# Normed rows on ScalarE, full convolution products first, and setup loads on another queue

**Trace summary.** The page is one execution under the profiler, slowest core; times in us unless marked ns, Lnnn a source line. Parts: engine busy times, 40 slices in busy tenths (PEclk is TensorE's granted clock), DMA queues, the critical chain, the costliest instruction groups (busy, mean ns, idle before and its releaser), DMA issues.

```text
span 1901.0 us, 41799 instructions
## 1 busy us (share of the span) xinstructions
PE 1805.7 (95%) x17146; PEld 1586.1 (83%) x17146; DVE 1110.4 (58%) x2955; ACT 743.6 (39%) x1508; POOL 425.5 (22%) x391
## 2 busy tenths in 40 slices
PE   4799999999999999878999999999999999999998
PEld 3688888888888888667888888888888888888887
DVE  2678888888888887655444434544444454445443
ACT  1445555555555555433332332323232323322232
POOL 3333333333333321111112111210220121112102
PEclk9899999999999999988999999999999999999999
DMA  3000000000000001111000000000000000000000
GB/s 96 7 7 19 18 18 18 18 19 18 19 18 18 19 13 46 57 52 55 1 23 23 23 2 23 23 6 19 23 23 2 23 23 24 1 23 23 1 23 23
DMA packets 29355, 42.39 MB, mean 22 GB/s; under 512 B 6000, under 2 KB 22768, under 8 KB 29168
## 3 DMA queue, kind: packets, MB, share of 16 engines
q1 hardware_dynamic: 23792, 33.49, 5.3%
q0 software_dynamic: 2048, 4.20, 0.8%
q10 hardware_dynamic: 3328, 2.04, 0.4%
HBM read 22.93 MB, written 16.78 MB: 21 GB/s over the span
## 4 chain that ended last, share of the span: by engine, by line
PE 77%; DVE 14%; DMA 3%; issue 3%; POOL 1%; SPq 1%; ACT 1%; DVEq 0%; POOLq 0%; ACTq 0%
PE ps L1416 11%; PE ps L1417 10%; PE ps L1418 10%; PE ps L1018 6%; DVE bxn L1281 4%; PE ps L815 4%; PE ps L1466 3%; PE ps L1482 3%; PE ps L946 3%; PE ps L962 3%; PE ps L896 3%; PE ps L816 3%; PE ps L817 3%; DMA h<-h_rows 3%; DVE bstats L1265 2%
## 5 line engine op out<-in xcount | busy, mean ns | idle before, releaser
L1255 POOL TENSOR_TENSOR hids_low<-hid,hids_high 128x512 fp32r<-128x512 f32 x96 | 123.7, 1294 | 752.8 <-ACT hids_high L1402 752.5
L515 POOL TENSOR_TENSOR rstd<-var,minus_half 128x4 f32<-128x4 f32 x80 | 83.4, 1042 | 401.0 <-DVE var L602 401.0
L673 DVE TENSOR_TENSOR att<-ps,causal 128x512 f32<-128x512 f32 x256 | 158.5, 681 | 14.7 <-PE ps L946 14.7
L754 ACT ACTIVATE xn<-x,shift,rstd 128x128 f32<-128x128 f32 x320 | 131.4, 486 | 79.0 <-DVE shift L607 79.0
L1416 PE MATMUL ps<-r_high,wq_high 128*128 128x256 f32 x512 | 147.3, 288 | 0.2 <-issue 0.2
L1418 PE MATMUL ps<-r_high,wq_low 128*128 128x256 f32 x512 | 144.7, 283 | 0.0
L1417 PE MATMUL ps<-r_low,wq_high 128*128 128x256 f32 x512 | 144.7, 283 | 0.0
L1402 ACT ACTIVATE hids_high<-hid 128x512 fp32r<-128x512 f32 x96 | 60.6, 631 | 187.1 <-PE ps L1418 114.4
L1018 PE MATMUL ps<-w_f,wide 128*128 128x128 f32 x1024 | 127.2, 278 | 0.0
L1018 PEld LDWEIGHTS ps<-w_f,wide 128*128 128x128 f32 x1024 | 120.6, 192 | 6.6 <-issue 5.0
L1318 DVE TENSOR_TENSOR m_low<-ps,m_high 128x512 fp32r<-128x512 f32 x32 | 22.1, 692 | 177.4 <-ACT m_high L1388 177.4
(11 more groups left out here) (350 smaller groups left out, 4909.4 us busy)
## 6 DMA issues: line engine op xcount, KB each, us to landing
h_rows<-h_out SPq DMA_DIRECT2D x16, 512.0 KB, 2.7
h<-h_rows SPq DMA_DIRECT2D x16, 512.0 KB, 3.6
out<-bxn SPq DMA_DIRECT2D x32, 256.0 KB, 2.3
taps<-in_filters ACTq DMA_DIRECT2D x1, 1024.0 KB
emb<-in_embed,idx POOLq DMA_INDIRECT x64
stage<-in_W_vT SPq DMA_DIRECT2D x2, 512.0 KB, 6.5
wk<-in_W_kT SPq DMA_DIRECT2D x1, 1024.0 KB, 4.9
wo<-in_W_oT SPq DMA_DIRECT2D x1, 1024.0 KB, 6.9
```

The lines of the kernel that those rows point to most:

```text
L515: pool.tensor_tensor(rstd[s][:], var[s][:], minus_half[:], ALU.pow)\
L673: dve.tensor_tensor(masked[:, :, PAIR * g:PAIR * g + PAIR, :], bank("qk", s, l, j, g, t)[:].rearrange("p (n r t) -> p n r t", n=2, r=PAIR) ...
L754: act.activation(xn[s][:, j, :], x[s][:, j, :], ACT.Identity, bias=shift[s][:, j:j + 1], scale=rstd[s][:, j:j + 1]).then_inc(xn_made[s].se ...
L1255: pool.tensor_tensor(hids[1][:, halves, :], hid[:, half, :], hids[0][:, halves, :].bitcast(F32), ALU.subtract).then_inc(hid_low[s].sem, 1)
```

**Old kernel.**

- time, median of three runs: 1904.93 us
- profiled execution: time: 1903.1 us
- its span: 1901.0 us
- TensorE busy (x matmuls): 1805.7 us (x17146)
- VectorE busy: 1110.4 us
- ScalarE busy: 743.6 us
- GpSimd busy: 425.5 us
- 80 to 690 us (tower): TensorE busy: 603.88 of 610 us
- 750 to 850 us (passage): TensorE busy: 80.44 of 100 us, granted clock 0.90
- 850 to 1820 us (second half): TensorE busy: 940.48 of 970 us, granted clock 0.99
- 0 to 30 us (start): TensorE busy: 7.62 of 30 us

**Computes.**

```python
# first half: token tower, two layers of width 128, 8 heads of width 16
x = embed[tokens] + position
for i in range(2):
    h = ln(x)                              # mean, variance, scale, bias
    q, k, v = h @ wq, h @ wk, h @ wv
    k, v = causal_conv(filters, k), causal_conv(filters, v)
    Z = einsum('bhsd,bhse->bhsde', v, k)
    g = relu(Z @ gate)**2 + eps
    o = q . (cumsum(g * Z) / (cumsum(g) + eps))
    x = x + unit(o) @ wo
    x = x + gelu(ln(x) @ ff1) @ ff2
h = ln(x) @ out                            # width 256

# second half
n = layernorm(h)
kv = einsum('bshd,bshe->bhde', n @ Wk.T, n @ Wv.T)   # no softmax, 16 heads of 64
h = h + (n @ Wq.T . kv / 8) @ Wo.T
n = layernorm(h)
out = h + (silu(n @ wg.T) * (n @ wu.T)) @ wd.T       # hidden width 768
```

**Patch.** Four things change. In the second half the normed rows, (h - mean) * rstd, move from VectorE to ScalarE as h * rstd + shift, with a shift per token that VectorE computes in one small instruction. The first transpose of a row waits for that row only, and no longer for all four. In the tower the two steps of a convolution, which had each done four heads (full products, then halves), now do the full products of all eight heads and then all halves. At the start, four of the six loads that the first weights need stand ahead of the token numbers of streams 1 to 3, the other two go to ScalarE's queue, and the filters (1 MB) and the feed-forward weights go to SyncE's queue, where the filters wait until the first block's embeddings have been gathered. All sort keys are new.

```diff
+            elif step == "b_shift":
                 dve.wait_ge(ln_rstd[s].sem, ln_rstd[s].at(t, b + 1))
-                for j in range(J):
-                    ins = dve.tensor_scalar(xn[s][:, j, :], h[s][:, j, :], mv[s][:, j, 0:1],
-                                            rstd[s][:, j:j + 1], ALU.subtract, ALU.mult)
-                ins.then_inc(xn_made[s].sem, 1)
+                dve.scalar_tensor_tensor(out=shift[s][:], in0=mv[s][:, :, 0], scalar=-1.0, in1=rstd[s][:],
+                                         op0=ALU.mult, op1=ALU.mult).then_inc(ln_step[s].sem, 1)
...
         def scalar(act, step, s, b, n, t):
-            if step == "b_high":
+            if step == "b_xn":
+                if b == 0 and t > 0:
+                    act.wait_ge(out_sent[s].sem, out_sent[s].at(t, 0))
+                    act.sem_inc(passed)
+                act.wait_ge(ln_step[s].sem, ln_step[s].at(t, 4 * b + 4))
+                for j in range(J):
+                    act.activation(xn[s][:, j, :], h[s][:, j, :], ACT.Identity, bias=shift[s][:, j:j + 1],
+                                   scale=rstd[s][:, j:j + 1]).then_inc(xn_made[s].sem, 1)
...
             if step == "b_turn":
-                pe.wait_ge(xn_made[s].sem, xn_made[s].at(t, b + 1))
                 out = claim(pe, "b_xT", s, b, n, t)
                 for j in range(J):
+                    if n == 0:
+                        pe.wait_ge(xn_made[s].sem, xn_made[s].at(t, J * b + j + 1))
                     ins = pe.transpose(out[:, P * j:P * j + P], xn[s][:, j, P * n:P * n + P], ident[:])
...
-            out = claim(pe, "conv", s, l, j, t, inputs=[(kv_made, 2 * l + 2)])[:].rearrange("p (h w) -> p h w", h=HALF)
             w = 2 * HD * NB
-            sources = [kv[s][:, HALF * j + h].rearrange("p c b v e -> p (c b v e)") for h in range(HALF)]
-            for h in range(HALF):
-                pe.matmul(out[:, h, :], taps[:, HALF * j + h, 0:P], sources[h], start=(h == 0), stop=True,
-                          skip_group_check=True)
-            for h in range(HALF):
-                for e in range(2):
-                    rows = slice(P // 2 * e, P // 2 * e + P // 2)
-                    ins = pe.matmul(out[rows, h, w:2 * w], taps[:, HALF * j + h, P + P // 2 * e:P + P // 2 * e + P // 2],
-                                    sources[h][:, 0:w], start=False, stop=True, skip_group_check=True)
-            ins.then_inc(p_conv[s].sem, 1)
+            for n in range(2):
+                out = claim(pe, "conv", s, l, n, t, inputs=[(kv_made, 2 * l + 2)]) if j == 0 else bank("conv", s, l, n, t)
+                out = out[:].rearrange("p (h w) -> p h w", h=HALF)
+                for h in range(HALF):
+                    head = HALF * n + h
+                    source = kv[s][:, head].rearrange("p c b v e -> p (c b v e)")
+                    if j == 0:
+                        pe.matmul(out[:, h, :], taps[:, head, 0:P], source, start=(h == 0), stop=True,
+                                  skip_group_check=True)
+                        continue
+                    for e in range(2):
+                        rows = slice(P // 2 * e, P // 2 * e + P // 2)
+                        ins = pe.matmul(out[rows, h, w:2 * w], taps[:, head, P + P // 2 * e:P + P // 2 * e + P // 2],
+                                        source[:, 0:w], start=False, stop=True, skip_group_check=True)
+                if j == 1:
+                    ins.then_inc(p_conv[s].sem, 1)
...
     def sync_setup(sp):
-        for s in range(STREAMS):
+        sp.dma_start(idx[0][:], a["token_ids"][0]).then_inc(idx_in[0].sem, 16)
+        for out, src in rows_loads[:4]:
+            sp.dma_start(out, src).then_inc(rows_in, 16)
+        for s in range(1, STREAMS):
             sp.dma_start(idx[s][:], a["token_ids"][s]).then_inc(idx_in[s].sem, 16)
-        for out, src in rows_loads:
-            sp.dma_start(out, src).then_inc(rows_in, 16)
         for out, src in heads_loads:
             sp.dma_start(out, src).then_inc(heads_in, 16)
+        sp.wait_ge(emb_in[0].sem, 16 * J)
+        sp.dma_start(taps[:].rearrange("p h (c t) -> p (h c) t", c=C), lagged).then_inc(taps_in, 16)
+        for out, src in mlp_loads:
+            sp.dma_start(out, src).then_inc(mlp_in, 16)
...
     def scalar_setup(act):
...
-        act.dma_start(taps[:].rearrange("p h (c t) -> p (h c) t", c=C), lagged).then_inc(taps_in, 16)
-        for out, src in mlp_loads:
-            act.dma_start(out, src).then_inc(mlp_in, 16)
+        for out, src in rows_loads[4:]:
+            act.dma_start(out, src).then_inc(rows_in, 16)
```

More of the change, by code:

```diff
@@ L33 @@
 GK_SLOTS, ATT_SLOTS = 1, 2
[L36 to L47, removed]
[3 rows of a table removed]
[L51 to L62, removed]
[3 rows of a table removed]
[L66 to L99, removed]
@@ L100 @@
-STARTS_B = [18544, 19804, 21063, 22331, 23597, 24855, 26122, 27379, 28651, 29919, 31192, 32462, 33729, 34994, 36266,
-            37525]
-PREPARE = [("w_load", 0, 16628), ("w_high", 0, 18487), ("w_low", 0, 18482), ("w_load", 1, 18383),
-           ("w_high", 1, 19110), ("w_low", 1, 18926), ("w_load", 2, 18456), ("w_high", 2, 19132),
-           ("w_low", 2, 19435), ("w_load", 3, 19370), ("w_high", 3, 19385), ("w_low", 3, 19459),
-           ("w_load", 4, 19409), ("w_scale", 4, 19527), ("w_high", 4, 19677), ("w_low", 4, 19631),
-           ("w_load", 5, 20147), ("w_scale", 5, 19631), ("w_high", 5, 19707), ("w_low", 5, 19639),
-           ("w_load", 6, 20297), ("w_scale", 6, 19749), ("w_high", 6, 19995), ("w_low", 6, 20156),
-           ("w_load", 7, 20708), ("w_scale", 7, 20029), ("w_high", 7, 20001), ("w_low", 7, 20209),
-           ("w_load", 8, 20831), ("w_scale", 8, 20459), ("w_high", 8, 20574), ("w_low", 8, 20627),
-           ("w_load", 9, 20914), ("w_scale", 9, 20583), ("w_high", 9, 20922), ("w_low", 9, 20946),
-           ("wk_load", 0, 17114), ("wo_load", 0, 18324)]
@@ L112 @@
-START_UP = [("first", 0, -5463), ("first", 1, 1787), ("first", 2, 559), ("first", 3, 2438), ("kv_rows", 0, -8250),
-            ("kv_bias", 0, -7715), ("kv_scale", 0, -7662), ("kv_high", 0, -6137), ("kv_add", 0, -6933),
-            ("kv_low", 0, -5630), ("q_bias", 0, -5470), ("q_scale", 0, 1506), ("q_high", 0, 1479),
-            ("q_add", 0, 1355), ("q_parts", 0, 1457), ("q_low", 0, 1677), ("gate_spread", 0, 1717),
-            ("f1_bias", 0, 2003), ("f1_scale", 0, 2299), ("f1_high", 0, 2384), ("f1_add", 0, 1876),
-            ("f1_low", 0, 2475), ("head_rows", 0, 1453), ("head_bias", 0, 2065), ("head_scale", 0, 2169),
-            ("head_high", 0, 2130), ("head_add", 0, 1878), ("head_low", 0, 2377)]
+PLACES_A = [("embed", 0, 0, 727), ("stats", 0, 0, 937), ("pow", 0, 0, 949), ("shift", 0, 0, 944), ("xn", 0, 0, 979),
+            ("turn", 0, 0, 954), ("high", 0, 0, 983), ("low", 0, 0, 972), ("bias", 0, 0, 1915), ("q", 0, 0, 1339),
+            ("q_out", 0, 0, 1617), ("kv", 0, 0, 966), ("kv_out", 0, 0, 979), ("kv", 0, 1, 970),
+            ("kv_out", 0, 1, 981), ("conv", 0, 0, 976), ("conv_out", 0, 0, 992), ("conv", 0, 1, 978),
+            ("conv_out", 0, 1, 1392), ("turn_v", 0, 0, 1424), ("vT_out", 0, 0, 1619), ("gate", 0, 0, 1708),
+            ("gate_mul", 0, 0, 1756), ("gated", 0, 0, 1873), ("state", 0, 0, 1792), ("state_low", 0, 0, 1922),
+            ("floor", 0, 0, 1879), ("qk", 0, 0, 1666), ("mask", 0, 0, 1441), ("qk", 0, 1, 1729),
+            ("mask", 0, 1, 1889), ("av", 0, 0, 1780), ("av", 0, 1, 1826), ("av", 0, 2, 1869), ("av", 0, 3, 1879),
+            ("apply", 0, 0, 1899), ("norm", 0, 0, 1916), ("sum", 0, 0, 1915), ("chain", 0, 0, 1948),
+            ("unit", 0, 0, 1960), ("unit_out", 0, 0, 1974), ("wo", 0, 0, 1967), ("wo_out", 0, 0, 1979),
+            ("stats", 1, 0, 1981), ("pow", 1, 0, 2624), ("shift", 1, 0, 1986), ("xn", 1, 0, 1992),
+            ("turn", 1, 0, 1987), ("high", 1, 0, 2403), ("low", 1, 0, 1992), ("bias", 1, 0, 2701),
[3 rows of a table added]
+            ("pow", 2, 0, 2936), ("shift", 2, 0, 2947), ("xn", 2, 0, 2956), ("turn", 2, 0, 2939),
+            ("high", 2, 0, 2978), ("low", 2, 0, 2954), ("bias", 2, 0, 3700), ("q", 1, 0, 2956),
+            ("q_out", 1, 0, 2987), ("kv", 1, 0, 2948), ("kv_out", 1, 0, 2957), ("kv", 1, 1, 2951),
+            ("kv_out", 1, 1, 2960), ("conv", 1, 0, 2959), ("conv_out", 1, 0, 2988), ("conv", 1, 1, 2967),
+            ("conv_out", 1, 1, 2990), ("turn_v", 1, 0, 2973), ("vT_out", 1, 0, 2990), ("gate", 1, 0, 2979),
+            ("gate_mul", 1, 0, 2987), ("gated", 1, 0, 2990), ("state", 1, 0, 2991), ("state_low", 1, 0, 2992),
+            ("floor", 1, 0, 3440), ("qk", 1, 0, 2977), ("mask", 1, 0, 2986), ("qk", 1, 1, 2984),
+            ("mask", 1, 1, 2991), ("av", 1, 0, 2987), ("av", 1, 1, 2988), ("av", 1, 2, 2991), ("av", 1, 3, 2992),
+            ("apply", 1, 0, 2992), ("norm", 1, 0, 3575), ("sum", 1, 0, 3235), ("chain", 1, 0, 3269),
+            ("unit", 1, 0, 3668), ("unit_out", 1, 0, 3280), ("wo", 1, 0, 3704), ("wo_out", 1, 0, 3500),
```

(89 more changed lines are left out.)

**Effect.** Run time went down by 1.1%.

The changed kernel took 1884.48 us (median of four runs, 1881.33 to 1888.48) where the kernel before took 1904.66 us: a ratio of 0.9893, 95% interval 0.9872 to 0.9914, 20.2 us less. The profiled execution after is the fastest of its four: it took 1881.33 us, its span is 1879.2 us. So the traces lie 21.8 us apart, a little more than the medians.

What follows compares the result with a forecast made beforehand. TensorE was taken to bound both halves, busy for 1805.7 of 1901.0 us. Second half 9, convolutions 3 and start 2 sum to 14 us saved, giving 1891 us, range 1881 to 1901.

Steps and rivals of the forecast that it cites:

- the second half: Blocks of the second half: most of the transposes' 0.85 us wait goes, counted as 0.6 us x 15 = 9 us.
- the convolutions: First half: running all sixteen full products together saves about 0.1 us in each of 32 convolutions, 3 us.
- the start: Kernel start: embedding add waits 1.75 us for the gather; with the filters' megabyte held back, 2 us gained.
- the transposes' wait: Second norm, second half: transposes wait 0.85 us a block for the normed rows; most of it should go.
- one more down product: Second half: the new order puts one more down product ahead of the transposes, helping remove their 0.85 us wait.
- The rows on ScalarE: Second half's normed rows: estimated 2.1 us on ScalarE plus 0.2 us for the shift, so ending no earlier.
- The feared case: ScalarE reaches rows late, behind activations: 0.6 us more in both norms of 16 blocks, 1919 us; slower 0.07.
- The Gram product's wait: Second half: Gram product waits 0.66 us a block for the rows' low parts; stays, its chain as long as before.

**Why the prediction was right in its direction and range, and where it was not.**

The forecast was 1891 us, in a range of 1881 to 1901 us; 1884.5 us was measured. The forecast had three terms: 9 us from the second half, 3 us from the convolutions, 2 us from the start.

**The main cause: a new order of the steps, earlier loads, and convolution products kept together.** No single piece carries the 20.2 us. The largest is the order of the second half: it brought 9.4 us in its trace, and with the second half's code put back as it was, only the order new, a block still took 64.68 us where it took 65.48 us before. Putting the setup loads back alone cost 6.0 us, undoing the grouping of the convolution's products alone cost 7.6 us, and the passage between the halves gave 5.6 us back.

That the forecast came within 6.5 us is in part luck: the start and the convolutions, put at 5 us together, brought more than twice that, and the passage, which no term held, took 5.6 us back.

**The second half: right size, reason only half right.** The forecast said that the transposes' wait of 0.85 us a block would mostly go, because three of four rows are transposed before the last is made and because one more down product stands ahead. A block fell from 65.48 to 64.81 us, 0.67 us, against the 0.6 us that was forecast. The size is in part luck as well: over fourteen blocks idle time fell by 13.3 us, the transposes' wait and a quarter of the Gram product's, and busy time grew by 4.0 us. The row-wise start and ScalarE had no part in the gain. With the rows back on VectorE a block took 64.66 us; with the transposes waiting for all four rows as well, so that only the order was new, it took 64.68 us and the kernel 1885.6 us. What does it is the work between attention's end and the transposes: 8.5 us of it now lies there (from 1253.8 to 1262.3 us in one block), and the rows end 7.1 us after its start; before, 5.8 us lay there and the rows ended 6.6 us after its start. Two down products more stand there, not one as the forecast read from the keys. With two of them moved behind the transposes by their keys the kernel took 1911.3 us although rows on ScalarE and row-wise waits stayed. In that run the three blocks that kept one or both of the products in front took 64.5 to 65.0 us and the other eleven 66.4 to 68.1 us.

**The rows on ScalarE: rightly judged not to end earlier.** They were estimated at 2.1 us and took 2.07 us. The feared case, ScalarE coming late to them for the activations ahead in its order, did not occur: in all 32 norms they start within 0.05 us of the shift's end.

**The Gram product's wait: forecast to stay, and it did by and large.** Its waits total 7.4 us where they were 9.9 us. Its chain begins with a load that waits for the last result of the same buffers, and no part of the change shortens that. With the rows back on VectorE it fell to 2.6 us, while a down product then waited 6.0 us in all.

**The convolutions: mis-sized.** The forecast took 0.1 us for each of 32 convolutions, from the longer time of eight full products against eight others (1.16 and 1.05 us). The halves, which gain as well, were left out: in one convolution the full products gain 0.20 us and the halves 0.15 us. Undoing the grouping alone cost 0.37 us in each block of two convolutions, 5.9 us over 16 blocks by the trace, and 7.6 us in the medians, where 3 us were forecast. Against the kernel before, a block of the tower is 0.25 us shorter (46.72 to 46.47 us), since the new order without the grouping made it 0.12 us longer.

**The start: mis-sized, with the wrong wait.** The forecast priced the 1.75 us for which the embedding add waited for its gather. The add did start 1.6 us earlier. The first convolution product came 3.9 us earlier, since what held it was the preparation of the first weights: it waited until 13.5 us for a bias of 128 KB, whose load took 8.00 us among the others, and stood ahead of the first statistics on VectorE. With the loads put back the kernel took 1890.5 us, and VectorE waited for that bias until 14.8 us. The loads alone in the old kernel brought 3.2 us. The first store of h came 12.6 us earlier; what the loads and the convolutions leave of that belongs to the new order of the start and to its clock (below), which no run has told apart.

**What was not forecast at all: the passage.** From the 14th store of h by the tower to the first result of the second half it took 180.1 us before and 185.7 us after; TensorE is busy for 155.5 us and 158.4 us of that, so half of the loss is idle time and half longer work. In all six kernels with the new order this stretch took 182.8 to 187.5 us; with the old order it took 180.1 us, and 180.3 us with the new loads. So it goes with the order; which step of it does it stays open.

**What to carry to other kernels.**

Where an engine with a fixed order waits for a chain on other engines, compare two lengths: the chain's, and that of the independent work that stands between the chain's start and its use. If the work is shorter, move more of it in between; a faster or another engine for the chain, or a use in smaller pieces, changes nothing once the work is the longer of the two, as 64.66, 64.68 and 64.81 us a block show. At the start of a kernel follow the chain of waits back to the one load that ends it, not to the load that is nearest to the work.

Read a change of keys as it falls in the engine's order, block by block, since blocks that start at unequal distances interleave in more than one way: here one edit gave blocks of 64.5 and of 66.8 us in one run.

**What the runs showed of the hardware.**

Four rows of 256 on VectorE took 1.38 us in one block and 2.38 us in another. Both from the kernel before, by its timeline; the second and the row of GpSimd that ran within it:

```profile
829.46 1.38 DVE L1281 TENSOR_SCALAR bxn<-h,bmv,brstd 128x256 f32<-128x256 f32 x4 [0.54 <-POOL brstd L1245]
```

```profile
1274.77 1.28 POOL L1255 TENSOR_TENSOR hids_low<-hid,hids_high 128x512 fp32r<-128x512 f32 x1 [1.01 <-ACT hids_high L1402]
```

The slow one ran from 1273.81 to 1276.19 us, over that instruction, and was 1.0 us longer: the last of its four instructions began at 1274.78 us, just behind the start of GpSimd's, and took 1.41 us where the others took 0.41 us. It was so throughout. In the kernel before, 30 of the 32 norms overlapped such an instruction and took 2.34 to 2.40 us, the other two 1.38 us; with the rows back on VectorE in the new order, 15 overlapped one and took 2.47 to 2.48 us, the other 17 took 1.37 to 1.39 us. The Trainium skill, page "SBUF — State Buffer", section "Who interferes with whom", says that VectorE's `tensor_scalar` can take a pair of ports that it shares with GpSimd and that the one which comes second then stands still; the traces agree so far as the longer times and GpSimd's instructions coincide. The rows on ScalarE took 2.06 to 2.08 us whether GpSimd was busy or not.

The start of the kernel does not take one time. The first store of h came at 153.63, 155.92, 158.18 and 159.07 us in four executions with the same tower and the same loads (the changed kernel, its rows back on VectorE, its down products moved, and its second half's code put back). The mean granted clock of TensorE up to 160 us was 0.94 in the first two, and 0.90 and 0.91 in the others. In the first of them sixteen convolution products at 25.8 us took 2.02 us, in the last 3.76 us, though the granted clock of the stretch from 24 to 30 us reads 1.00 in both. That reading says little: it counts only what the clock records of a trace show as withheld, and these begin at 25.0 us in the first and at 29.8 us in the last. In all eight kernels' traces the first eight of these products start 0.21 us apart where they lie ahead of the first record (six traces), and 0.11 us apart where they lie behind it (two), a factor of two as between the clock's two levels of 1.2 and 2.4 GHz. So the difference goes with the moment at which the clock rose.
